# Softplus in one function of ScalarE with two more drives on GpSimd, and a short convolution read from PSUM

## The chip, the cores and the metric

The kernel runs as one program on all eight cores of a Trainium2 chip. Each of the four images goes to two cores. A core computes all layers for all tokens of its image by itself, except the last matmuls of the last layer, of which it makes half the output columns; the cores don't wait for each other. The metric is the device time of the slowest core in microseconds (us). The engines of a core are called PE (TensorE, matmuls), DVE (VectorE), ACT (ScalarE), POOL (GpSimd) and SP (SyncE, which issues transfers). SBUF is the on-chip memory, PSUM the banks into which PE writes.

## The reference, cut to what matters

Four layers follow one another. The change touches layer 0, a selective state-space model (Mamba) over 4096 tokens in two channel orders, and layer 3, a bidirectional one computed in chunks (SSD). All else (layer 1, the attention and the experts of layer 2, the experts of layer 3) stays as it is.

```python
# layer 0
dt = softplus(x_dbl[..., :dt_rank] @ W_dt.T + b_dt)
def step(h, inp):                       # one scan over tokens, 16 states a channel
    dt_t, B_t, C_t, u_t = inp
    dA = exp(dt_t[..., None] * A)                               # "fade"
    h = dA * h + (dt_t * u_t)[..., None] * B_t[:, None, :]      # scan; second term "drive"
    return h, einsum('bdn,bn->bd', h, C_t)                      # h * C is "seen", summed over n
# layer 3, forwards and backwards
z, xbc, dt = split(x @ in_proj)
xp = pad(xbc, K - 1)                                            # K = 4 taps
conv = sum(xp[:, i:i + l, :] * conv_w[:, i] for i in range(K)) + conv_b
xbc = silu(conv)                                                # xh, B and C
dt = softplus(dt + dt_bias)
y = ssd(xh, dt, A, B, C) + xh * D
yg = y * silu(z)
out = (yg * rsqrt(mean(yg * yg) + eps) * norm_w) @ out_proj
```

## The kernel before

Every engine has a program of its own, written by hand; they meet on semaphores. An engine works through its program in order, so a wait holds up all that stands behind it on that engine.

**Layer 0** (`build_mamba`) takes 8 tiles of 512 tokens in 2 channel orders, 16 runs. A run has 16 state steps, each over two halves of 128 channels. In a step ACT makes the fade (Exp of dt, L1046) into one of three PSUM banks of a ring, DVE makes the drive (dtu times B, L1115, from a PSUM copy `dtu_ps` of dt times u) and then two scans (L1127), POOL makes `seen` (L1207), and PE sums it over the states in PSUM (L941). The drives of states 2 and 7 (`POOL_DRIVES`) are made by POOL (L1171), four steps ahead. States and `seen` have four buffers, drives five. Between these stands the preparation of the next run: PE's projections and convolution into one bank `pre_ps` (L895, L904), ACT's Silu of u and the gate at step 2 with a table load on either side (L1006 to L1011), and the Softplus of the step sizes at steps 5 and 6. That Softplus is put together from other functions: Abs, Relu and two Exps a half on ACT (L1026 to L1034), a product on POOL (L1157, `small`), a Ln on ACT into a ring bank (L1039), a maximum on DVE (L1102, `top`), and a sum on POOL (L1163, `add_up`). Then POOL makes dtu (L1185, `times_u`), and at step 13 ACT copies it to `dtu_ps` (L991, `copy_dtu`). This copy waits until all drives of the run before are made, on DVE and on POOL, as there is one `dtu_ps`; at step 14 DVE makes the next run's drive of state 0 from it. The first run's Softplus is made in the preamble (`scalar_step`, `vector_step`).

**Layer 3** (`run_ssd`) has a loop over 16 tiles of 512 tokens, 8 a direction, of four chunks each. PE projects a tile two ahead into two PSUM banks in turn, in the order of `FILLS` (Z0, Z1, MS, X0, X1, BC, OUT): Z is the gate, X and BC what is convolved, MS the mean square, OUT the output projection. ACT copies each of X0, X1, BC from its bank to SBUF (`xbc`, L2331) and makes tap 0 (L2335); the bank is free after that. DVE adds taps 1 to 3 from `xbc` (L2464) and copies the last three columns to the other end for the next tile (L2452). ACT makes the Silus of Z, X, B and C in one group (L2345 to L2360). For each chunk PE makes the products of C and B and turns X and B (`chunk_in`, L2224 to L2227), later the states and outputs (`chunk_out`, L2236 to L2251); DVE, ACT and POOL make the operands between. Chunk 3 of a tile is finished inside the next tile, after which DVE adds the skip term (L2512, `skip`), POOL gates (L2626) and later multiplies by the rstd (L2639, `norm`), and PE projects (OUT, L2207). A stretch ahead of the loop (the prologue) makes the step sizes of all tiles.

The wait of the copy of dtu:

```python
def copy_dtu(r):
    wait_driven(act, NS * r)
    act.wait_ge(dtu_done, HALVES * (r + 1))
    nc.scalar.activation(dtu_ps[:], dtu[r % 2][:], ACT.Copy).then_inc(dtu_copied, 1)
```

## Time and profile before

| what | us |
| --- | --- |
| median of 3 runs (2231.38 to 2235.38) | 2232.52 |
| the profiled execution | 2223.83 |
| its span, slowest core (cores: 2210.3 to 2221.5) | 2221.5 |
| preamble and first layer norm, to about | 68 |
| layer 0's sixteen runs, about | 68 to 960 |
| layers 1 and 2, about | 960 to 1632 |
| layer 3's loop, about | 1690 to 2066 |

| busy, us | PE | DVE | ACT | POOL |
| --- | --- | --- | --- | --- |
| 100 to 960 (860 us, layer 0) | 720.91 | 846.94 | 561.96 | 792.18 |
| 1700 to 2100 (400 us, layer 3) | 326.24 | 321.94 | 321.44 | 204.62 |

The windows tell which engine is full in a stage. The listing by line gives the mean duration of an operation, which counts the part in which it overlaps its neighbour on the same engine. The timeline gives the start and the duration of one row, which can hold several equal operations (x3), and in brackets the idle time ahead of it with the engine that ended it. PEclk is the clock granted to PE as a share of full speed.

### The profile page before, as it was taken

Reading aid. Unit: us, or ns where it says so; the run is one execution under the profiler, and the core shown is the slowest. Engines: PE = TensorE matmul, PEld = TensorE weight load, DVE = VectorE, ACT = ScalarE, POOL = GpSimd, SP = SyncE. Lnnn points to the kernel's source line nnn. Section 1 sums busy time; section 2 is a strip of 40 time slices with the busy share of each in tenths; the row PEclk is TensorE's granted clock in tenths of the full one; section 3 lists DMA queues with packets and bytes.
Section 4 is the critical chain, followed back from the end, with each engine's and each line's share of the span. In section 5 each row is a group of like instructions: output and inputs, shape, how many; then the busy total and the mean of one; then the engine's idle time right before and its main releaser. Section 6 shows DMA issues by size and latency. Waiting matters only on the chain. (4 is left out here: it accounts for less than half of the span.)

```text
span 2221.5 us, 24046 instructions; the slowest of 8 cores (2210.3 to 2221.5 us)
## 1 busy us (share of the span) xinstructions
PE 1866.7 (84%) x6873; PEld 837.9 (38%) x6873; DVE 1728.3 (78%) x2390; ACT 1286.9 (58%) x2445; POOL 1154.6 (52%) x747
## 2 busy tenths in 40 slices
PE   7788888888888888678879999987876987888677
PEld 3333333333333333223334444433543544444343
DVE  4799999999999999956578888875027889988341
ACT  4666666666666666442255555544037888887410
POOL 1599999999999999955700000011002555554210
PEclk9999999999999999899889999989987899898889
DMA  4344444444444444400042000001923432331055
GB/s 86 130 150 151 152 149 152 151 152 151 153 152 153 153 153 153 151 1 1 1 142 70 1 1 1 1 0 58 305 54 91 109 91 76 103 97 48 0 177 147
DMA packets 87825, 225.92 MB, mean 102 GB/s; under 512 B 16678, under 2 KB 43022, under 8 KB 69262
## 3 DMA queue, kind: packets, MB, share of 16 engines
q1 hardware_dynamic: 86170, 224.38, 32.1%
q8 instruction: 55, 0.90, 0.2%
q14 instruction: 76, 0.62, 0.1%
...
## 5 line engine op out<-in xcount | busy, mean ns | idle before, releaser
L1207 POOL TENSOR_TENSOR m_seen<-m_state,m_c_wide 128x1024 f32<-128x1024 f32 x256 | 600.3, 2357 | 77.2 <-DVE m_state L1127 65.2
L1127 DVE TENSOR_TENSOR_SCAN m_state<-m_fade_ps,m_carried,m_driven 128x512 f32<-128x512 f32 x512 | 623.2, 1263 | 10.8 <-ACT m_fade_ps L1046 10.8
L941 PE MATMUL m_y_ps<-m_seen,k_ident 128*128 128x512 f32 x1024 | 508.4, 626 | 56.2 <-POOL m_seen L1207 56.1
L1046 ACT ACTIVATE m_fade_ps<-m_dt,m_decay 128x512 f32<-128x512 f32 x512 | 347.8, 687 | 283.1 <-DVE m_state L1127 281.2
L941 PEld LDWEIGHTS m_y_ps<-m_seen,k_ident 128*128 128x128 f32 x1024 | 194.0, 197 | 349.6 <-issue 231.4
L1115 DVE TENSOR_TENSOR m_driven<-m_dtu_ps,m_b_wide 128x1024 f32<-128x1024 f32 x224 | 267.7, 1201 | 5.0 <-ACT m_dtu_ps L991 4.1
L1584 ACT ACTIVATE at_weight<-at_score_ps,at_below 128x512 f32<-128x512 f32 x256 | 175.9, 687 | 147.3 <-PE at_score_ps L1544 115.6
L223 POOL TENSOR_TENSOR k_x<-k_x,f_raw 128x512 f32<-128x512 f32 x8 | 12.5, 1558 | 359.1 <-DVE f_raw L217 359.1
L904 PE MATMUL m_pre_ps<-l_normed,m_wconv_t 128*128 128x512 f32 x240 | 135.1, 660 | 65.2 <-ACT m_u L976 52.0
L1596 DVE TENSOR_TENSOR at_w_low<-at_weight,at_w_high 128x512 f16<-128x512 f32 x256 | 177.3, 692 | 8.8
L1594 DVE CAST at_w_high<-at_weight 128x512 f16<-128x512 f32 x256 | 109.1, 426 | 46.3 <-ACT at_weight L1584 16.9
L1542 PE MATMUL at_score_ps<-aq_q_low,aq_q_high 128*128 128x512 f16 x256 | 98.0, 383 | 6.4 <-POOL at_never L1520 6.4
L904 PEld LDWEIGHTS m_pre_ps<-l_normed,m_wconv_t 128*128 128x128 f32 x240 | 48.6, 211 | 135.1 <-ACT m_u L976 63.7
L1171 POOL TENSOR_TENSOR m_driven<-m_dtu,m_b_wide 128x1024 f32<-128x1024 f32 x32 | 75.3, 2353 | 44.5 <-POOLq L36 44.5
L1543 PE MATMUL at_score_ps<-aq_q_high,aq_q_low 128*128 128x512 f16 x256 | 98.0, 383 | 0.0
L1544 PE MATMUL at_score_ps<-aq_q_high 128*128 128x512 f16 x256 | 97.8, 382 | 0.0
L1558 PE MATMUL at_out_ps<-at_w_high,aq_v_high 128*128 128x512 f16 x256 | 97.0, 379 | 0.0
L1560 PE MATMUL at_out_ps<-at_w_high,aq_v_low 128*128 128x512 f16 x256 | 97.0, 379 | 0.0
L1563 PE MATMUL at_out_ps<-at_w_low,aq_v_high 128*128 128x512 f16 x256 | 97.0, 379 | 0.0
L2464 DVE SCALAR_TENSOR_TENSOR s_conv<-s_xbc,b_sbconv_w,s_conv 128x512 f32<-128x512 f32 x72 | 79.2, 1100 | 15.9 <-ACT s_conv L2335 14.2
L2609 POOL TENSOR_TENSOR s_xdd<-s_xdt,b_scalars 128x256 f32<-128x256 f32 x64 | 51.3, 802 | 73.3 <-DVE s_xdt L2477 73.1
L2368 ACT ACTIVATE s_seg_ps<-s_wide,b_scalars 128x128 f32<-128x128 f32 x256 | 78.4, 350 | 11.5 <-DMA s_pairs<-sf_rows 7.0
...
## 6 DMA issues: line engine op xcount, KB each, us to landing
...
```

Source lines behind the costliest of these rows:

```text
L904: last = nc.tensor.matmul(pre_ps[:], wconv_t[v][:, h, k, :], normed[:, bass.ds(t * TILE + k, TILE)], start=(k == 0), stop=(ends and t > 0))
L941: nc.tensor.matmul(y_ps[h][:], const.ident[:], seen[:, n % AHEAD, h, :], start=False, stop=(n == NS - 1)).then_inc(y_done, 1)
L1046: nc.scalar.activation(ring_bank("fade", q, n, h)[:], dt[q % 2][:, h, :], ACT.Exp, scale=decay[:, h, n:n + 1]).then_inc(fade_done, 1)
L1115: nc.vector.tensor_tensor(driven[:, s % DRIVES, :, :], dtu_ps[:], b_wide[g % 2][:, s % ROWS, :].unsqueeze(1).to_broadcast([CH, HALVES, TILE]),
L1127: nc.vector.tensor_tensor_scan(state[:, n % AHEAD, h, :], ring_bank("fade", q, n, h)[:], driven[:, s % DRIVES, h, :], carried[q % 2][:, h, ...
L1207: nc.gpsimd.tensor_tensor(seen[:, n % AHEAD, :, :], state[:, n % AHEAD, :, :], c_wide[g % 2][:, s % ROWS, :].unsqueeze(1).to_broadcast([CH ...
L1542: nc.tensor.matmul(score_ps[g % SCORES][:], q_high[:, keys], q_low[:, queries], start=True, stop=False)
L1543: nc.tensor.matmul(score_ps[g % SCORES][:], q_low[:, keys], q_high[:, queries], start=False, stop=False)
L1544: last = nc.tensor.matmul(score_ps[g % SCORES][:], q_high[:, keys], q_high[:, queries], start=False, stop=not at_diagonal)
L1584: nc.scalar.activation(weight[:, g % SLOTS, :], score_ps[g % SCORES][:], ACT.Exp, bias=below[:, 0:1], scale=1.0 / math.sqrt(CH), accum_out ...
L1594: nc.vector.tensor_copy(w_high[:, g % SLOTS, :], weight[:, g % SLOTS, :]).then_inc(w_split, 1)
L1596: nc.vector.tensor_tensor(w_low[:, g % SLOTS, :], weight[:, g % SLOTS, :], w_high[:, g % SLOTS, :], ALU.subtract).then_inc(w_done, 1)
```

## The change

In layer 0 ACT makes the step sizes with its own Softplus function. At step 5 it only takes the first half from the bank with the bias (Identity); at step 6 it loads the table, makes Softplus of both halves, and loads the table of Exp again. `small`, `top`, `add_up` and the Lns are gone, with them the ring places of the Lns. `times_u` moves from steps 10 and 11 to 8 and 9, and POOL makes the drives of states 2, 7, 10 and 15. The first run's step sizes are made likewise in the preamble, and layer 3's in its prologue.

In layer 3 the taps are read from the PSUM bank: ACT's tap 0 and DVE's taps 1 to 3 are cut to the columns whose source lies in the tile (`spans`), and the bank is free only after the last tap. The three columns at the tile's edge, which need the tile before, are made by POOL (`edges`, six small operations a tile) from three columns that ACT saves (`tails`). X1 and BC are projected one tile ahead instead of two, early in the tile.

```diff
-    SMALL_AT, TOP_AT, ADD_AT = (6, 7), (9, 10), (9, 10)
-    DTU_AT, POOL_LEAD, POOL_DRIVES = (10, 11), 4, (2, 7)
+    DTU_AT, POOL_LEAD, POOL_DRIVES = (8, 9), 4, (2, 7, 10, 15)
...
                         act.wait_ge(pre_filled, FILL[r, f"DT{h}"] + 1)
-                        nc.scalar.activation(soft[:, h, :], pre_ps[:], ACT.Abs, bias=dt_b[:, h:h + 1]).then_inc(soft_step, 1)
                         wait_past(act, dtu_done, HALVES * (r - 1))
-                        nc.scalar.activation(dt[b][:, h, :], pre_ps[:], ACT.Relu, bias=dt_b[:, h:h + 1]
-                                             ).then_inc(pre_drained, 1)
-                        nc.scalar.activation(soft[:, h, :], soft[:, h, :], ACT.Exp, scale=-1.0).then_inc(soft_step, 1)
-                        nc.scalar.activation(soft_small[:, h, :], soft[:, h, :], ACT.Exp, scale=-0.5).then_inc(soft_step, 1)
+                        if h == 0:
+                            nc.scalar.activation(dt[b][:, h, :], pre_ps[:], ACT.Identity, bias=dt_b[:, h:h + 1]
+                                                 ).then_inc(pre_drained, 1)
+                        else:
+                            act.wait_ge(pre_drained, FILL[r, "DT0"] + 1)
+                            nc.scalar.activation(dt[b][:, 0, :], dt[b][:, 0, :], ACT.Softplus).then_inc(dt_done, 1)
+                            nc.scalar.activation(dt[b][:, h, :], pre_ps[:], ACT.Softplus, bias=dt_b[:, h:h + 1]
+                                                 ).then_inc(dt_done, 1)
+                            nc.scalar.preload_act_table_set("natural_log_exp_and_others")
+                            act.wait_ge(dt_done, HALVES * (r + 1))
+                            act.sem_inc(pre_drained, 1)
...
+        CONVOLVED = ("X0", "X1", "BC")
+        ORDER = ("X1", "BC", "Z0", "Z1", "MS", "X0", "OUT")
...
             if what.startswith("OUT"):
                 return added, adds(t) + 1
+            if what in CONVOLVED:
+                return conv_done, convolved(t, what)
             return pre_drained, drains(t, what) + 1
...
                     chunk_in(t, k, 0)
+                    if after_this:
+                        prepare(t, "X1", t + 1, 1 - k)
                     if before:
                         chunk_out(t - 1, 1 - k, SUBS - 1)
                     chunk_in(t, k, 1)
+                    if after_this:
+                        prepare(t, "BC", t + 1, 1 - k)
                     chunk_out(t, k, 0)
...
-                    nc.scalar.activation(xbc[:, n, here:here + TILE], bank(t, k, what)[:], ACT.Copy).then_inc(pre_drained, 1)
...
+                    wait_past(act, halo_done, r)
+                    last3 = slice(0, EDGE) if way(r).back else slice(TILE - EDGE, TILE)
+                    nc.scalar.activation(tails[:, r % 2, n, :], bank(t, k, what)[:, last3], ACT.Copy).then_inc(tail_saved, 1)
+                    out, src = spans(r, 0)
+                    nc.scalar.activation(conv[:, n, out], bank(t, k, what)[:, src], ACT.Identity,
                                          bias=way(r).conv_b[:, n:n + 1], scale=way(r).conv_w[:, n, 0:1]).then_inc(tap0_done, 1)
...
                         nc.vector.scalar_tensor_tensor(
-                            out=conv[:, n, :], in0=xbc[:, n, tap(r, j):tap(r, j) + TILE], scalar=way(r).conv_w[:, n, j:j + 1],
-                            in1=conv[:, n, :], op0=ALU.mult, op1=ALU.add).then_inc(done, 1)
+                            out=conv[:, n, out], in0=bank(r - (2 if n == 0 else 1), 0, CONVOLVED[n])[:, src],
+                            scalar=way(r).conv_w[:, n, j:j + 1], in1=conv[:, n, out], op0=ALU.mult, op1=ALU.add
+                        ).then_inc(done, 1)
...
+                    for m in range(EDGE):
+                        nc.gpsimd.tensor_tensor(halo[m][:], tails[:, (r - 1) % 2, :, src],
+                                                w.conv_w[:, :, m:m + 1].to_broadcast([CH, CONV, width]), ALU.mult
+                                                ).then_inc(halo_step, 1)
...
                     fade(t, k, 3)
+                    if after_next:
+                        edges(t + 2)
                     if before:
                         norm(t - 1)
```

**POOL in layer 0,** from the drive of a run's state 7 on (`m_dtu1` is the next run's). Before:

```order
L1171 TENSOR_TENSOR m_driven<-m_dtu0,m_b_wide1 128x1024
L1207 TENSOR_TENSOR m_seen<-m_state,m_c_wide1 128x1024 x3
L1157 TENSOR_TENSOR m_soft_small<-m_soft_small,m_soft 128x512
L1207 TENSOR_TENSOR m_seen<-m_state,m_c_wide1 128x1024
L1157 TENSOR_TENSOR m_soft_small<-m_soft_small,m_soft 128x512
L1207 TENSOR_TENSOR m_seen<-m_state,m_c_wide0 128x1024 x2
L1163 TENSOR_TENSOR m_dt1<-m_dt1,m_soft_top 128x512
L1207 TENSOR_TENSOR m_seen<-m_state,m_c_wide0 128x1024
L1185 TENSOR_TENSOR m_dtu1<-m_dt1,m_u1 128x512
L1163 TENSOR_TENSOR m_dt1<-m_dt1,m_soft_top 128x512
L1207 TENSOR_TENSOR m_seen<-m_state,m_c_wide0 128x1024
L1185 TENSOR_TENSOR m_dtu1<-m_dt1,m_u1 128x512
```

After:

```order
L1108 TENSOR_TENSOR m_driven<-m_dtu0,m_b_wide1 128x1024
L1140 TENSOR_TENSOR m_seen<-m_state,m_c_wide1 128x1024 x3
L1108 TENSOR_TENSOR m_driven<-m_dtu0,m_b_wide0 128x1024
L1140 TENSOR_TENSOR m_seen<-m_state,m_c_wide1 128x1024
L1140 TENSOR_TENSOR m_seen<-m_state,m_c_wide0 128x1024
L1122 TENSOR_TENSOR m_dtu1<-m_dt1,m_u1 128x512
L1140 TENSOR_TENSOR m_seen<-m_state,m_c_wide0 128x1024
L1122 TENSOR_TENSOR m_dtu1<-m_dt1,m_u1 128x512
L1140 TENSOR_TENSOR m_seen<-m_state,m_c_wide0 128x1024 x2
L1108 TENSOR_TENSOR m_driven<-m_dtu0,m_b_wide1 128x1024
L1140 TENSOR_TENSOR m_seen<-m_state,m_c_wide1 128x1024 x3
```

`small` and `add_up` are gone, `times_u` stands earlier, and two more drives of the same run (`m_dtu0`) stand behind the `seen` of states 6 and 11.

**ACT in layer 0,** steps 5 and 6 of a run (`m_dt0` are the next run's step sizes). Before:

```order
L1026 ACTIVATE m_soft<-m_pre_ps,m_dt_b 128x512
L1028 ACTIVATE m_dt0<-m_pre_ps,m_dt_b 128x512
L1031 ACTIVATE m_soft<-m_soft 128x512
L1034 ACTIVATE m_soft_small<-m_soft 128x512
L1046 ACTIVATE m_fade_ps1<-m_dt1,m_decay 128x512
L1061 ACTIVATE m_carried1<-m_state 128x2x2
L1046 ACTIVATE m_fade_ps2<-m_dt1,m_decay 128x512
L1026 ACTIVATE m_soft<-m_pre_ps,m_dt_b 128x512
L1028 ACTIVATE m_dt0<-m_pre_ps,m_dt_b 128x512
L1031 ACTIVATE m_soft<-m_soft 128x512
L1034 ACTIVATE m_soft_small<-m_soft 128x512
L1046 ACTIVATE m_fade_ps0<-m_dt1,m_decay 128x512
```

After:

```order
L1008 ACTIVATE m_fade_ps1<-m_dt1,m_decay 128x512
L993 ACTIVATE m_dt0<-m_pre_ps,m_dt_b 128x512
L1008 ACTIVATE m_fade_ps2<-m_dt1,m_decay 128x512
L1020 ACTIVATE m_carried1<-m_state 128x2x2
L1008 ACTIVATE m_fade_ps0<-m_dt1,m_decay 128x512
L997 ACT_TABLE_LOAD
L997 ACTIVATE m_dt0<-m_dt0 128x512
L998 ACTIVATE m_dt0<-m_pre_ps,m_dt_b 128x512
L1000 ACT_TABLE_LOAD
L1008 ACTIVATE m_fade_ps1<-m_dt1,m_decay 128x512
```

The eight activations among four fades have become an Identity among fades and, ahead of the next fade, one piece of two table loads and two Softplus.

**PE in layer 3,** around the end of a tile (`s_y` is the OUT projection, `b_xh` into `s_pre_ps` those of X and BC, `s_turn_ps` chunk 0's inputs). Before:

```order
L2251 MATMUL s_y_ps0<-s_mix2,s_xdt0 64x128 x2
L2251 MATMUL s_y_ps1<-s_mix2,s_xdt0 64x128 x2
L2207 MATMUL s_pre_ps1<-b_xh,b_sfin_w 128x512
L2207 MATMUL s_pre_ps0<-b_xh,b_sfin_w 128x512
L2207 MATMUL s_pre_ps1<-s_y,b_sfout_w 128x512 x2
L2224 MATMUL s_turn_ps<-s_c_t0,s_b_t0 128x128
L2226 MATMUL s_turn_ps<-k_ident,s_xs0 128x128 x2
L2227 MATMUL s_turn_ps<-k_ident,s_b_t0 128x64
L2236 MATMUL s_state_ps<-s_xdd1,s_b_tok1 128x256
```

After:

```order
L2199 MATMUL s_y_ps0<-s_mix2,s_xdt0 64x128 x2
L2199 MATMUL s_y_ps1<-s_mix2,s_xdt0 64x128 x2
L2155 MATMUL s_pre_ps1<-s_y,b_sfout_w 128x512 x2
L2172 MATMUL s_turn_ps<-s_c_t0,s_b_t0 128x128
L2174 MATMUL s_turn_ps<-k_ident,s_xs0 128x128 x2
L2175 MATMUL s_turn_ps<-k_ident,s_b_t0 128x64
L2155 MATMUL s_pre_ps0<-b_xh,b_sfin_w 128x512
L2184 MATMUL s_state_ps<-s_xdd1,s_b_tok1 128x256
```

The projections of X1 and BC have left the place ahead of OUT; that of X1 now stands behind chunk 0's inputs, ahead of the last chunk's states.

## Rows read from the trace of the kernel before

**Rows 1.** Windows: us, busy PE, PEld, DVE, ACT, POOL (instructions), clock, DMA; one run.

```profile
512.80:568.30 55.50, 49.09 (x108) 19.58 (x107) 54.79 (x49) 37.81 (x63) 51.64 (x27) 0.96 0.43 152
```

**Rows 2.** Lines of layer 0, 100 to 960 us: busy us, mean ns, idle before.

```profile
L1127 DVE TENSOR_TENSOR_SCAN m_state<-m_fade_ps,m_carried,m_driven 128x512 f32<-128x512 f32 x496 | 603.4, 1262 | 8.5 <-ACT m_fade_ps L1046 8.5
L1207 POOL TENSOR_TENSOR m_seen<-m_state,m_c_wide 128x1024 f32<-128x1024 f32 x249 | 583.9, 2357 | 67.8 <-DVE m_state L1127 55.8 <-PE m_y_ps L941 8.3 <-issue 3.4
...
L1115 DVE TENSOR_TENSOR m_driven<-m_dtu_ps,m_b_wide 128x1024 f32<-128x1024 f32 x215 | 257.0, 1201 | 4.1 <-ACT m_dtu_ps L991 4.1
...
L1171 POOL TENSOR_TENSOR m_driven<-m_dtu,m_b_wide 128x1024 f32<-128x1024 f32 x30 | 70.6, 2353 | 0.0
...
L1157 POOL TENSOR_TENSOR m_soft_small<-m_soft_small,m_soft 128x512 f32<-128x512 f32 x29 | 37.2, 1282 | 0.0
...
L1102 DVE TENSOR_TENSOR m_soft_top<-m_fade_ps,m_soft_small 128x512 f32<-128x512 f32 x30 | 19.9, 662 | 0.0
...
L1006 ACT ACT_TABLE_LOAD x14 | 18.0, 1283 | 0.2
```

**Rows 3.** Timeline of DVE, layer 0: start, us, operation, [idle before and releaser].

```profile
511.24 1.22 DVE L1115 TENSOR_TENSOR m_driven<-m_dtu_ps,m_b_wide 128x1024 f32<-128x1024 f32 x1 [0.26 <-ACT m_dtu_ps L991]
...
533.85 3.63 DVE L1127 TENSOR_TENSOR_SCAN m_state<-m_fade_ps,m_carried,m_driven 128x512 f32<-128x512 f32 x3 [0.44 <-ACT m_fade_ps L1046]
...
566.80 1.22 DVE L1115 TENSOR_TENSOR m_driven<-m_dtu_ps,m_b_wide 128x1024 f32<-128x1024 f32 x1 [0.27 <-ACT m_dtu_ps L991]
```

**Rows 4.** Timeline of POOL, layer 0, the same run.

```profile
527.70 2.35 POOL L1207 TENSOR_TENSOR m_seen<-m_state,m_c_wide 128x1024 f32<-128x1024 f32 x1 [1.13 <-DVE m_state L1127]
530.02 2.50 POOL L1179 TENSOR_TENSOR m_gated<-m_gated,m_gate 128x512 f32<-128x512 f32 x2
...
537.11 6.98 POOL L1207 TENSOR_TENSOR m_seen<-m_state,m_c_wide 128x1024 f32<-128x1024 f32 x3
```

**Rows 5.** Timeline of ACT, layer 0, the same run.

```profile
510.18 1.03 ACT L991 ACTIVATE m_dtu_ps<-m_dtu 128x1024 f32<-128x1024 f32 x1 [0.22 <-POOL m_dtu L1185]
...
528.37 1.28 ACT L1006 ACT_TABLE_LOAD   x1
...
533.12 1.91 ACT L1046 ACTIVATE m_fade_ps<-m_dt,m_decay 128x512 f32<-128x512 f32 x3
```

**Rows 6.** Timeline of PE in the preamble.

```profile
53.51 2.07 PE L288 MATMUL ln_centred<-ln_in,k_center 128*128 128x512 f32 x2 [6.33 <-DVE ln_in L374]
```

**Rows 7.** Lines of layer 3, 1680 to 2110 us: the taps, backward direction.

```profile
L2464 DVE SCALAR_TENSOR_TENSOR s_conv<-s_xbc,b_sbconv_w,s_conv 128x512 f32<-128x512 f32 x72 | 79.2, 1100 | 15.9 <-ACT s_conv L2335 14.2
```

**Rows 8.** Timeline of DVE in layer 3's prologue.

```profile
1667.04 2.32 DVE L2464 SCALAR_TENSOR_TENSOR s_conv<-s_xbc,b_sfconv_w,s_conv 128x512 f32<-128x512 f32 x3
1669.28 0.42 DVE L2567 TENSOR_TENSOR s_y<-s_y,s_square 128x256 f32<-128x256 f32 x1
```

**Rows 9.** Timeline of DVE in layer 3's loop, one tile.

```profile
1786.19 1.41 DVE L2512 SCALAR_TENSOR_TENSOR s_y<-s_xs,b_sfd_skip,s_y_ps 128x512 f32<-128x512 f32 x2
...
1793.45 2.76 DVE L2464 SCALAR_TENSOR_TENSOR s_conv<-s_xbc,b_sfconv_w,s_conv 128x512 f32<-128x512 f32 x3
...
1809.15 1.21 DVE L2500 SCALAR_TENSOR_TENSOR s_state<-s_state,b_scalars,s_state_ps 64x64 f32<-64x64 f32 x4
1810.39 1.41 DVE L2512 SCALAR_TENSOR_TENSOR s_y<-s_xs,b_sfd_skip,s_y_ps 128x512 f32<-128x512 f32 x2
```

**Rows 10.** Timeline of ACT, the same tile.

```profile
1796.25 0.63 ACT L2356 ACTIVATE s_b_t<-s_conv 64x512 f32<-64x512 f32 x1 [0.17 <-DVE s_conv L2464]
```

**Rows 11.** Timeline of PE, the end of that tile.

```profile
1807.44 0.66 PE L2251 MATMUL s_y_ps<-s_mix,s_xdt 128*64 128x128 f32 x8
...
1813.08 1.12 PE L2207 MATMUL s_pre_ps<-b_xh,b_sfin_w 128*128 128x512 f32 x2
```

**Rows 12.** Windows of two tiles of layer 3 (columns as in the first group).

```profile
1762.30:1786.40 24.10, 23.04 (x93) 12.64 (x94) 21.08 (x46) 20.46 (x41) 13.28 (x13) 0.79 0.40 110
1810.50:1834.60 24.10, 18.95 (x92) 10.31 (x92) 21.57 (x46) 20.83 (x44) 13.15 (x13) 1.00 0.40 110
```

More of the change, by code:

```diff
@@ L1044, in decays @@
                         act.wait_ge(dt_done, HALVES * q + h + 1)
-                    wait_ring(act, "fade", q, n, h)
-                    nc.scalar.activation(ring_bank("fade", q, n, h)[:], dt[q % 2][:, h, :], ACT.Exp, scale=decay[:, h, n:n + 1]
+                    wait_ring(act, q, n, h)
+                    nc.scalar.activation(ring_bank(q, n, h)[:], dt[q % 2][:, h, :], ACT.Exp, scale=decay[:, h, n:n + 1]
                                          ).then_inc(fade_done, 1)
@@ L1051, in decays_at @@
                         n, h, q = k % STEPS // HALVES, k % HALVES, k // STEPS
-                        for half in range(HALVES):
-                            if h == 0 and n == TOP_AT[half] and q + 1 < RUNS:
-                                logs(q + 1, half)
                         decays(n, h, q)
@@ L1132, in step @@
                     s = q * NS + n
-                    r = q + 1
-                    for h in range(HALVES):
-                        if r < RUNS and n == TOP_AT[h]:
-                            top(r, h)
                     for ahead in DRIVE_AT[n][:1]:
@@ L2066, in place, with spans, edge @@
         return way(t).place(t % NT)
-    def tap(r, k):
-        return TAPS - 1 - k if way(r).back else k
+    EDGE = TAPS - 1
+    def spans(r, k):
+        shift = EDGE - k
+        late, early = slice(shift, TILE), slice(0, TILE - shift)
+        return (early, late) if way(r).back else (late, early)
+    def edge(r):
+        return slice(TILE - EDGE, TILE) if way(r).back else slice(0, EDGE)
     with Part(nc, "s") as part:
-        xbc = part.sb("xbc", [CH, CONV, TILE + TAPS - 1])
+        tails = part.sb("tails", [CH, 2, CONV, EDGE])
+        halo = [part.sb(f"halo{k}", [CH, CONV, EDGE - k]) for k in range(EDGE)]
         conv = part.sb("conv", [CH, CONV, TILE])
@@ L2113, in run_ssd @@
         early = [b[:].rearrange("p h (k c) -> p (h k) c", k=2) for b in (y, square)]
-        dt, a, e, small, log, da, run = [
-            early[n // 4][:, n % 4, :].rearrange("p (d s h) -> p d s h", d=DIRS, s=CHUNKS) for n in range(7)]
+        dt, da, run = [
+            early[0][:, n, :].rearrange("p (d s h) -> p d s h", d=DIRS, s=CHUNKS) for n in range(3)]
         rows_out = early[1][:, 3, :].rearrange("p (d c) -> p d c", d=DIRS)
@@ L2141, in drains, with convolved @@
         def drains(t, what):
-            return sum(1 for _, w in FILLS[:FILLS.index((t, what))] if not w.startswith("OUT"))
+            return sum(1 for _, w in FILLS[:FILLS.index((t, what))] if not w.startswith("OUT") and w not in CONVOLVED)
+        def convolved(t, what):
+            n = CONVOLVED.index(what)
+            return CONV * (t + (2 if n == 0 else 1)) + n + 1
         def adds(t):
@@ L2291, in _ @@
                 pe.wait_ge(loaded, 16 * loads_small)
-                for what in ("X0", "X1"):
-                    prepare(-2, what, 0, 0)
+                prepare(-2, "X0", 0, 0)
+                prepare(-1, "X1", 0, 0)
                 pe.wait_ge(made, MADE)
@@ L2313, in _ @@
                 last.then_inc(rows_turned, 1)
-                for what in ("X0", "X1"):
-                    prepare(-1, what, 1, 1)
-                prepare(-1, "BC", 1, 1)
+                for what in ("Z0", "Z1"):
+                    prepare(-1, what, 0, 0)
+                prepare(-1, "X0", 1, 1)
                 pe.wait_ge(prepared, 2)
@@ L2325, in taken @@
                 def taken(t, k, what, n):
-                    r = t + 2
-                    if n == 0:
-                        wait_past(act, tail_done, r + 1)
+                    r = t + (2 if n == 0 else 1)
                     wait_past(act, pre_filled, fill(t, what) + 1)
-                    here = 0 if way(r).back else TAPS - 1
-                    nc.scalar.activation(xbc[:, n, here:here + TILE], bank(t, k, what)[:], ACT.Copy).then_inc(pre_drained, 1)
-                    wait_past(act, pre_drained, drains(t, what) + 1)
                     wait_past(act, silu_done, SILUS * r)
-                    nc.scalar.activation(conv[:, n, :], xbc[:, n, tap(r, 0):tap(r, 0) + TILE], ACT.Identity,
+                    wait_past(act, halo_done, r)
[3 more added lines that the diff above has]
+                    nc.scalar.activation(conv[:, n, out], bank(t, k, what)[:, src], ACT.Identity,
                                          bias=way(r).conv_b[:, n:n + 1], scale=way(r).conv_w[:, n, 0:1]).then_inc(tap0_done, 1)
@@ L2417, in _ @@
                 taken(-2, 0, "X0", 0)
-                taken(-2, 0, "X1", 1)
+                taken(-1, 0, "X1", 1)
                 act.wait_ge(heads_kept, 1)
                 nc.scalar.activation(minus_a, heads[:, 1], ACT.Exp).then_inc(minus_done, 1)
-                act.wait_ge(dt_step, 2)
-                nc.scalar.activation(e, a, ACT.Exp).then_inc(e_done, 1)
-                act.wait_ge(e_done, 1)
-                nc.scalar.activation(small, e, ACT.Exp, scale=-0.5).then_inc(small_done, 1)
-                nc.scalar.activation(log, e, ACT.Ln, bias=almost_one).then_inc(log_done_dt, 1)
-                taken(-2, 0, "BC", 2)
+                act.wait_ge(dt_step, 1)
+                nc.scalar.activation(dt, dt, ACT.Softplus).then_inc(softened, 1)
+                taken(-1, 0, "BC", 2)
                 silus(-1, 0)
```

196 lines of the change are left out of this document (65 added, 131 removed).

## The prediction

> **What bounds the kernel now.** The profiled execution has a span of 2221.5 us and took 2223.83; the median of the runs shown is 2232.52, 8.7 more, so a sum of savings made on the trace is taken from the median. I read the windows by stage first, then the lines of each stage, then the timelines of the engine that is busy throughout. Layer 0 repeats 16 runs of 16 state steps, one run every 566.80 − 511.24 = 55.56 us [rows 3]. In one run DVE is busy 54.79 of 55.5 us, POOL 51.64, PE 49.09 and ACT 37.81 [rows 1]: DVE is the bound, POOL 3 us behind it. DVE's work there is 32 scans, 14 drives and 2 `top` maxima [rows 2]; it stands still only twice a run, 0.26 us ahead of the next run's first drive (for ACT's copy of dtu) and 0.44 us behind ACT's Silu block [rows 3]. In layer 3 a tile takes 1810.39 − 1786.19 = 24.20 us from skip to skip [rows 9], and no engine is full: DVE is busy 21 to 21.6 of 24.1 us, PE 19 to 23, ACT 20.5 [rows 12]. There a loop of waits sets the period: DVE's taps, ACT's Silus of b_t and c_t, PE's chunk 0, POOL's gating and norm, the rstd, PE's OUT and chunk 3, DVE's state and again the skip.
>
> **Layer 0: the period of a run.** Neighbouring operations overlap, so listed means must be scaled. DVE's 32 × 1.263 + 14 × 1.201 + 2 × 0.662 = 58.55 stand for 54.79 busy [rows 1, 2], .078 an operation: a scan is worth 1.185, a drive 1.12, a `top` .585. POOL's overlap is about .04: `seen` 2.32 (6.98 for three [rows 4]), a drive 2.31, a 128x512 operation 1.24. The change takes two drives and two `top` from DVE: 54.79 − 2.24 − 1.17 = 51.4. POOL gains two drives and loses `small` and `add_up`, four 128x512 operations: 51.64 + 4.62 − 4.96 = 51.3. The two engines would be level, and with DVE's present 0.7 of stalls [rows 3] the run would take 52.1.
>
> There is a new wait, though. ACT's copy of dtu into PSUM, and behind it DVE's drive of the next run's state 0, wait for all drives of the old run, now those of states 10 and 15 on POOL too; the listing shows state 15's drive behind the `seen` of state 11. The last place at which POOL waits for DVE is `seen` of state 2, after 1.13 us idle [rows 4]. From its start POOL runs through to the drive's end: 10 `seen` 23.2, 3 drives 6.93, gating 2.5 [rows 4], times_u 2.5, so 35.1; with the copy's 1.03 [rows 5] and .1 of passing on, 36.2. DVE has from its scans of state 2 to that drive 11 pairs of scans 26.07, 8 drives 8.96 and the Silu stall .44: 35.5. So DVE waits some .9 (before: .26, [rows 3]), and the period is 51.4 + .44 + .9 = 52.7, a gain of 2.86. By POOL's bound from below it is no less than 51.3 (gain 4.2); should POOL run without a gap and the copy be late by another .5, 53.2 (gain 2.3).
>
> **Layer 0: ACT's new block.** Eight activations and two Lns a run become an Identity, two Softplus and two table loads in one piece. A table load takes 1.283 us here, 14 of them alike [rows 2]. Softplus isn't in the trace; other 128x512 functions take .62 to .69 [rows 2, 5], and I take .69, so the block is 1.28 + .69 + .69 + 1.28 less overlaps, 3.8. The Silu block beside it takes 533.12 − 528.37 = 4.75 and stalls DVE .44 [rows 3, 5], hence the three fade banks cover 4.3 and the new block hides, with .5 to spare. At twice the price of an activation, 1.4, the block is 5.3 and the stall 1.0, most of which the .9 of waiting for dtu swallows, since POOL sets that. The Lns' two ring banks go, which only frees fades.
> The row for one load is 1.283 us, and a Silu block with two loads and three activations ends in 4.75 [rows 5]. The Trainium skill ("ScalarE: Activation LUTs", What ACT_TABLE_LOAD costs) puts a switch at some 2.66 us with a drain behind the load; by it the new block would be an estimated 6.6 and each run 1.4 us longer, but the Silu block would then take over 7, which the trace doesn't show.
>
> **Layer 0: sum.** 15 runs × 2.86 = 42.9; the last run, with no successor, gains two drives, 2.2. In the preamble DVE loses the eight Softplus helpers of the first run, while PE waits 6.33 us there for DVE [rows 6]; between 1 and 6.3 I take 4, as DVE's work in that place is mostly this. Together 49.
>
> **Layer 3: taps.** Nine taps a tile on DVE now cost 1.10 us with both inputs in SBUF [rows 7], but .77 each where POOL is idle (2.32 for three, [rows 8]). The nearest DVE operation with one input in PSUM is the skip, 1.41 for two [rows 9]: I take .70, bounds .68 and .80. Six taps stand between the skip's end, 1787.5, and the end of the BC taps, 1793.45 + 2.76 = 1796.2: 8.7 us, which falls to about 6.9. But a bank is now held until its last tap, so the fill for Z1 waits for BC's taps: 1.12 for the two matmuls [rows 11], .1, and .5 for Z1's Silu ahead of b_t's. That puts b_t's Silu at 8.6 to 8.7 us behind the skip; now it starts at 1796.25, 8.74 behind [rows 10]. This gain is eaten.
> PSUM as a source costs nothing against a copy by these rows (.70 to .77). The Trainium skill ("VectorE: DVE Perf Modes", Rules for kernel authors) says of work on a matmul's output: accept the plain rate from PSUM, or copy first "if you'll do many ops"; the errata table on the same page has 62 cycles more for a PSUM source, which over nine taps would be an estimated .6 us a tile, 8 us in all.
>
> **Layer 3: PE's order.** X1's fill moves behind chunk 0's inputs, thus ahead of chunk 3's last matmuls, and BC's ahead of chunk 0's. Chunk 3's matmuls end at 1807.44 + .66 = 1808.1 now, and DVE uses them at 1809.15 [rows 9, 11]: the slack of 1.05 is about the added 1.12. At full clock the tile stays at 24.2. But PE now has some 6.6 us of each tile on the loop (OUT, chunk 0's inputs, X1, chunk 3, Z1). Its work takes 18.95 us a tile at a granted clock of 1.00 and 23.04 at .79, and today both tiles last 24.1 [rows 12]. Over 13 such windows, between these two in clock, PE's mean is 20.4, 8% above the fast one; 8% of 6.6 is .5 a tile, 13 tiles 6.5. ACT drops three copies and adds three narrow ones; POOL's six edge operations a tile are narrow and stand ahead of norm, where it waits for the rstd anyway. In the prologue three small DVE operations of .42 [rows 8] leave the chain: −1.2. Layer 3: +5.
>
> **Sum:** −49 + 5 = −44; 2232.5 − 44 = 2188 (2180 on the profiled execution's scale).
>
> **The rivals.**
> A (this forecast, .50): 2181 to 2196, for a period of 52.3 to 53.0 and layer 3 between 0 and +8.
> B (.20): layer 3's tiles shorten by 1 to 2.4 us, as Z1's Silu is hidden or the 2 us of shorter taps [rows 9] come through elsewhere; 14 tiles × 1 to 2.4 = 14 to 33 on top: 2155 to 2174. For it: DVE loses 3 us of busy time a tile. Against: DVE isn't the bound there [rows 12].
> C (.15): layer 0's run is 53.5 to 54.2, by a Softplus block of 6 us or more, or POOL's drive of state 15 later than worked out; 15 × .8 to 1.5 = 12 to 22 back: 2200 to 2210. The skill's drain would end here. Against: [rows 5].
> D (.11): PE or ACT in the loop is later by 1.5 to 3 us a tile (X1's fill, Z1, the held bank): +20 to +40: 2206 to 2226.
> E (.04), slower than before: PE's matmuls lie on layer 3's loop and the granted clock stays at the lower of its levels, 1.2 GHz, through it, as PE waits more. Then 18.95 of work doubles to 38, 14 more than the 24.1 that now hold it [rows 12]: over 13 tiles +180 at the worst. It outweighs layer 0's 49 from 3.8 us a tile, that is 6.6 us of PE work on the loop at .63 of full speed; the clock in the windows of before lay between .79 and 1.00.
> That the change doesn't do what it says, by the listings, is no case here.
>
> **How the numbers follow.** The likeliest is A, 2188. C and D above and B below hold .46; the range from 2164 to 2206 leaves out about half of B, most of D, and E. Faster by over 0.2% (4.5 us, about what a measurement tells from no change) holds A, B, C and all of D but its end: .95; within 0.2% .01; slower .04.
>
> **What would show each step.** Layer 0: drives a run on DVE 12 and on POOL 4; the run's period 52.7; the first drive of a run waiting about .9 for the dtu copy, which waits for POOL's drive; no stall behind the Softplus block, whose length is 3.8. Layer 3: taps at .70; Z1's Silu ahead of b_t's with a wait on PE; tiles of 24.2 where the clock is 1.00 and up to 25 where it is .8. The forecast is wrong if the block stalls DVE by more than 1 us, if POOL isn't at 51 of 52.7, or if tiles of layer 3 leave 24 to 25 us.

## The result, and the profile after

The changed kernel takes 2195.32 us (median of 4 runs, 2192.56 to 2200.29), the kernel before 2231.95: 36.6 us less, a ratio of 0.987 with a 95% interval of 0.9844 to 0.9897. The profiled execution took 2192.56, its span is 2190.8. The stages, each the median over the eight cores of the difference between starts in their timelines (first scan, end of the last scan, DVE's first operation in layer 3's prologue, first and last skip), tell where the time went. Medians of columns don't add up exactly; the spans of the two profiled executions differ by 31.5 us, the medians of 4 runs each by 36.6.

| us | to the first scan | layer 0's runs | layers 1 and 2 | layer 3's prologue | its loop | rest | span |
| --- | --- | --- | --- | --- | --- | --- | --- |
| before | 69.7 | 889.0 | 701.3 | 50.1 | 356.5 | 149.1 | 2215.8 |
| after | 62.1 | 852.6 | 702.0 | 49.9 | 367.8 | 148.2 | 2184.3 |
| difference | -7.6 | -36.4 | +0.7 | -0.2 | +11.3 | -0.9 | -31.5 |
| predicted | -4 | -45.1 | 0 | -1.2 | +6.5 | 0 | -44 |

**Layer 0.** The windows of two runs after (columns as in [rows 1]): one of 53.0 us and one of 54.2.

```profile
485.70:538.70 53.00, 49.33 (x109) 19.68 (x108) 51.39 (x45) 36.83 (x59) 51.28 (x25) 0.98 0.44 160
431.45:485.65 54.20, 45.31 (x95) 17.27 (x94) 51.36 (x44) 36.07 (x58) 51.35 (x25) 0.95 0.43 159
```

The page's costliest groups have DVE's drives and POOL's, 192 and 64, that is 12 and 4 a run:

```profile
L1067 DVE TENSOR_TENSOR m_driven<-m_dtu_ps,m_b_wide 128x1024 f32<-128x1024 f32 x192 | 230.2, 1199 | 18.6 <-ACT m_dtu_ps L959 17.6
...
L1108 POOL TENSOR_TENSOR m_driven<-m_dtu,m_b_wide 128x1024 f32<-128x1024 f32 x64 | 150.7, 2354 | 37.9 <-POOLq L36 37.9
```

The work per run is what was worked out: DVE 51.39 (51.4), POOL 51.28 (51.3). The timelines of the first of these runs on DVE, POOL and ACT (start, us, operation, idle before and releaser):

```profile
485.65 1.22 DVE L1067 TENSOR_TENSOR m_driven<-m_dtu_ps,m_b_wide 128x1024 f32<-128x1024 f32 x1 [1.17 <-ACT m_dtu_ps L959]
...
508.26 3.63 DVE L1079 TENSOR_TENSOR_SCAN m_state<-m_fade_ps,m_carried,m_driven 128x512 f32<-128x512 f32 x3 [0.44 <-ACT m_fade_ps L1008]
...
530.33 7.15 DVE L1079 TENSOR_TENSOR_SCAN m_state<-m_fade_ps,m_carried,m_driven 128x512 f32<-128x512 f32 x6
538.65 1.23 DVE L1067 TENSOR_TENSOR m_driven<-m_dtu_ps,m_b_wide 128x1024 f32<-128x1024 f32 x1 [1.17 <-ACT m_dtu_ps L959]
...
532.86 2.35 POOL L1140 TENSOR_TENSOR m_seen<-m_state,m_c_wide 128x1024 f32<-128x1024 f32 x1 [0.36 <-DVE m_state L1079]
535.17 2.34 POOL L1108 TENSOR_TENSOR m_driven<-m_dtu,m_b_wide 128x1024 f32<-128x1024 f32 x1
...
516.12 1.28 ACT L997 ACT_TABLE_LOAD   x1
517.41 0.63 ACT L997 ACTIVATE m_dt<-m_dt 128x512 f32<-128x512 f32 x1
517.95 0.67 ACT L998 ACTIVATE m_dt<-m_pre_ps,m_dt_b 128x512 f32<-128x512 f32 x1
518.64 1.28 ACT L1000 ACT_TABLE_LOAD   x1
519.93 1.96 ACT L1008 ACTIVATE m_fade_ps<-m_dt,m_decay 128x512 f32<-128x512 f32 x3
...
537.59 1.03 ACT L959 ACTIVATE m_dtu_ps<-m_dtu 128x1024 f32<-128x1024 f32 x1 [1.12 <-issue]
```

From drive to drive it is 538.65 - 485.65 = 53.00 us, where [rows 3] had 55.56. The stall behind the Silu block is the same .44; the wait for the copy of dtu grew from .26 to 1.17. Read it backwards: the copy at 537.59 starts .08 behind the end of POOL's drive (535.17 + 2.34; its row says issue, but its program makes it wait for this drive), the drive follows `seen` of state 11 (532.86), and this one waited .36 us for DVE's scan. The Softplus block lies between 516.12 and 519.93, 3.81 us, and DVE shows no stall there. The Trainium skill ("ScalarE: Activation LUTs", What ACT_TABLE_LOAD costs) adds a drain of some 1.38 us to a load; the trace doesn't agree, as 1.29 us after a load's start the next activation runs, both times.

Six of the 14 full runs take 54.1 to 54.2 instead. One of them on PE, ACT and DVE:

```profile
442.23 1.23 PE L863 MATMUL m_pre_ps<-l_normed,m_wgate_t 128*128 128x512 f32 x2 [2.38 <-ACT m_u L944]
443.26 3.51 PE L909 MATMUL m_y_ps<-m_seen,k_ident 128*128 128x512 f32 x4
...
446.81 1.08 ACT L954 ACTIVATE m_gated<-m_y_ps 128x512 f32<-128x512 f32 x2 [1.75 <-PE m_y_ps L909]
...
455.26 3.63 DVE L1079 TENSOR_TENSOR_SCAN m_state<-m_fade_ps,m_carried,m_driven 128x512 f32<-128x512 f32 x3 [1.67 <-ACT m_fade_ps L1008]
```

PE had waited 2.38 us for ACT's u, its sums of y then took 3.51 us (1.88 in the other runs), ACT's copy of y waited 1.75 for them, and its next fades came so late that DVE stood still for 1.67 us. PE waits 2.37 to 2.40 us there in ten of the 14 runs; in six of them the clock fell, in four it didn't, and what decides that is not shown. The granted clock of the sums, and of a place in layer 3 that comes next, by windows:

```profile
443.30:446.70 3.40, 3.40 (x5) 0.96 (x3) 3.40 (x4) 1.27 (x2) 3.37 (x2) 0.52 0.60 217
...
1806.20:1808.20 2.00, 2.00 (x4) 0.97 (x4) 1.42 (x4) 0.37 (x1) 1.24 (x2) 0.50 0.82 290
```

**Layer 3.** A tile on DVE, PE and ACT:

```profile
1797.62 1.41 DVE L2446 SCALAR_TENSOR_TENSOR s_y<-s_xs,b_sfd_skip,s_y_ps 128x512 f32<-128x512 f32 x2
...
1803.62 2.32 DVE L2397 SCALAR_TENSOR_TENSOR s_conv<-s_pre_ps,b_sfconv_w,s_conv 128x510 f32<-128x510 f32 x3
...
1822.82 1.41 DVE L2446 SCALAR_TENSOR_TENSOR s_y<-s_xs,b_sfd_skip,s_y_ps 128x512 f32<-128x512 f32 x2
...
1802.51 2.07 PE L2155 MATMUL s_pre_ps<-b_xh,b_sfin_w 128*128 128x512 f32 x2 [2.12 <-DVE s_conv L2397]
...
1806.15 2.07 PE L2155 MATMUL s_pre_ps<-b_xh,b_sfin_w 128*128 128x512 f32 x2
...
1809.80 1.12 PE L2155 MATMUL s_pre_ps<-s_square_sum,k_mean 128*128 128x512 f32 x2
...
1808.26 0.60 ACT L2290 ACTIVATE s_gate<-s_pre_ps 128x512 f32<-128x512 f32 x1 [1.69 <-PE s_pre_ps L2155]
1808.76 0.62 ACT L2301 ACTIVATE s_b_t<-s_conv 64x512 f32<-64x512 f32 x1
```

The tile grew from 24.20 [rows 9] to 1822.82 - 1797.62 = 25.20 us. From the skip's end (1799.0) to the end of BC's taps (1803.62 + 2.32 = 1805.9) it takes 6.9 us, as forecast. But Z1's matmuls behind them take 2.07 us, in every tile, and not 1.12 [rows 11]: PE stood still for 2.12 us ahead of Z0's fill, and in the window of Z1's fill the granted clock is 0.50, which is 1.2 GHz. ACT waits 1.69 us for Z1, and b_t's Silu starts 9.7 us behind the skip's end, not 8.7 [rows 10]. In the preamble PE's wait of 6.33 us [rows 6] has shrunk to two small ones:

```profile
48.84 1.12 PE L288 MATMUL ln_centred<-ln_in,k_center 128*128 128x512 f32 x2 [0.89 <-DVE ln_in L374]
...
51.23 1.12 PE L288 MATMUL ln_centred<-ln_in,k_center 128*128 128x512 f32 x2 [0.42 <-DVE ln_in L374]
```

That is 5.0 us less of waiting. Another 2.5 come from the matmuls behind the wait, the ten records of the layer norm: before, PE was busy with them for 7.39 us at a granted clock of 0.61 (53.50 to 60.90), after, for 4.92 us at 1.00 (48.80 to 54.20).

One thing about the times that follow: in part of the runs a pair of cores shows a lower granted clock in the attention, which no kernel here touches (0.91 against 0.99 in the trace with two drives), and takes some 25 to 30 us more, so the stages decide where a median is lifted by it.

### The profile page after: what moved, and what is told of

The parts are those of the page before. It is cut to its first block and busy times, and to the rows that moved or that the text cites. A ratio compares the mean times of both kernels' runs of the same rounds, so it can differ in the third digit from the quotient of the medians.

```text
span 2190.8 us, 23879 instructions; the slowest of 8 cores (2179.6 to 2190.8 us)
## 1 busy us (share of the span) xinstructions
PE 1867.6 (85%) x6873; PEld 847.9 (39%) x6873; DVE 1622.8 (74%) x2299; ACT 1244.6 (57%) x2365; POOL 1142.1 (52%) x803
## 5 line engine op out<-in xcount | busy, mean ns | idle before, releaser
L909 PE MATMUL m_y_ps<-m_seen,k_ident 128*128 128x512 f32 x1024 | 500.8, 619 | 42.3 <-POOL m_seen L1140 42.3
L1067 DVE TENSOR_TENSOR m_driven<-m_dtu_ps,m_b_wide 128x1024 f32<-128x1024 f32 x192 | 230.2, 1199 | 18.6 <-ACT m_dtu_ps L959 17.6
L223 POOL TENSOR_TENSOR k_x<-k_x,f_raw 128x512 f32<-128x512 f32 x8 | 12.5, 1557 | 356.8 <-DVE f_raw L217 356.8
L1108 POOL TENSOR_TENSOR m_driven<-m_dtu,m_b_wide 128x1024 f32<-128x1024 f32 x64 | 150.7, 2354 | 37.9 <-POOLq L36 37.9
L872 PE MATMUL m_pre_ps<-l_normed,m_wconv_t 128*128 128x512 f32 x240 | 127.0, 625 | 29.4 <-ACT m_u L944 23.1
L2434 DVE SCALAR_TENSOR_TENSOR s_state<-s_state,b_scalars,s_state_ps 64x64 f32<-64x64 f32 x248 | 69.2, 279 | 62.5 <-PE s_y_ps L2199 56.5
L2530 POOL TENSOR_TENSOR s_xdd<-s_xdt,b_scalars 128x256 f32<-128x256 f32 x64 | 39.3, 614 | 83.6 <-DVE s_xdt L2411 83.6
```

Source lines behind the costliest of these rows:

```text
L872: last = nc.tensor.matmul(pre_ps[:], wconv_t[v][:, h, k, :], normed[:, bass.ds(t * TILE + k, TILE)], start=(k == 0), stop=(ends and t > 0))
L909: nc.tensor.matmul(y_ps[h][:], const.ident[:], seen[:, n % AHEAD, h, :], start=False, stop=(n == NS - 1)).then_inc(y_done, 1)
L1067: nc.vector.tensor_tensor(driven[:, s % DRIVES, :, :], dtu_ps[:], b_wide[g % 2][:, s % ROWS, :].unsqueeze(1).to_broadcast([CH, HALVES, TILE]),
L1108: nc.gpsimd.tensor_tensor(driven[:, s % DRIVES, :, :], dtu[q % 2][:], b_wide[g % 2][:, s % ROWS, :].unsqueeze(1).to_broadcast([CH, HALVES, ...
```

## The experiments

All times stand beside runs of the kernel before on the same chip, where its median was 2220.7 to 2222.6; for the four added matmuls there is no such time, and the stages alone are compared. Stages and spans are medians over the cores, as above.

**Layer 0's part alone:** the changed kernel with `run_ssd` as it was before.

> Layer 0 and its preamble as changed, layer 3 as it was before. If layer 3's part costs what the trace after shows (a tile 25.13 us in place of 24.15, and some 2 us more ahead of the loop), this kernel takes 14 to 16 us less than the changed one: about 2180, with tiles of 24.1 to 24.2. If layer 3's longer tile comes from something that layer 0's part brings along (a warmer chip, a lower clock), the tile stays at 25 and the time at 2195. By the prediction's sum (layer 3 +5) it would be 2190.

Layer 0's runs 852.9 us, the loop of layer 3 356.9, the span 2173.8, which is 10.5 below the changed kernel; the lowest run took 2181.99, the ratio is open (0.9886, 0.9747 to 1.0025). That is less than the 14 to 16 expected: the stretch ahead of the loop, put at some 2 us, costs nothing by the medians. Most tiles are back at 24.0 to 24.2: layer 3's loss is its own.

**Layer 3's part alone:** the kernel before with the new `run_ssd`.

> The kernel before with layer 3's part of the change alone (taps from PSUM, edges on POOL, PE's new order, the prologue's Softplus). If the two parts simply add, layer 3's costs the 1 us a tile and 1 to 3 us ahead of the loop that the trace after shows: tiles of 25.1, Z1's two matmuls at 2.08 us in most tiles, 14 us slower than before. By the prediction's step it would be 5 slower; if the shorter taps pay where layer 0 hasn't changed, faster.

Ratio 1.0068 (1.0041 to 1.0095), 2231.93 to 2252.01 against 2220.69: slower, by 11 in the lowest run. The loop takes 369.0, 12.5 more than before, with Z1's fill at 2.07 or 2.08 in all tiles of the slowest core. The parts add up: the gain is all from layer 0 and the preamble.

**Two drives on POOL, as before,** with the new Softplus:

```diff
-    DTU_AT, POOL_LEAD, POOL_DRIVES = (8, 9), 4, (2, 7, 10, 15)
+    DTU_AT, POOL_LEAD, POOL_DRIVES = (8, 9), 4, (2, 7)
```

> The changed kernel with POOL making only the drives of states 2 and 7, as before. DVE then has 14 drives: 53.6 us of work a run, .44 behind the Silu block and .26 for the copy, so a period of 54.3, 1.3 a run more than the changed kernel: 2215, and the two drives are worth 20 us of the gain while Softplus itself is worth 1.2 us a run. If the drives brought nothing (POOL being as full as DVE), the period stays at 53 and the time at 2195.

The runs take 2205.4 to 2236.1, the lowest four within 2210.4; the ratio over all is 0.9995 (0.995 to 1.0039) and tells little. Layer 0's runs take 869.4, 16.8 more than with four drives and 19.6 less than before. A run is 54.02 (54.3 was expected), without any wait for the copy, or 54.7 to 55.2 where the sums of y are late, eight of 14 on the slowest core. There the sums take 1.88 at full clock but start late: the clock had fallen further ahead, behind a wait of PE of 3.7 us at the convolution (granted clock 0.50 from 489.90 to 495.30). So in an undisturbed run Softplus alone is worth 55.56 - 54.02 = 1.54 us a run, more than the 1.17 of the two `top`, as the wait of .26 goes too; the two drives free 2.24 on DVE and bring 1.02, since 1.17 come back as the wait.

**The drive of state 15 ahead of `seen` of state 11:**

```diff
+                    early = (s + POOL_LEAD) % NS == NS - 1 and s + POOL_LEAD < RUNS * NS
+                    if early:
+                        drive(s + POOL_LEAD)
                     pool.wait_ge(scan_done, HALVES * (s + 1))
...
-                    if by_pool(s + POOL_LEAD) and s + POOL_LEAD < RUNS * NS:
+                    if by_pool(s + POOL_LEAD) and s + POOL_LEAD < RUNS * NS and not early:
```

> The changed kernel, with POOL's drive of state 15 ahead of its seen of state 11 instead of behind it. Theory: DVE's wait of 1.17 us a run is a chain from the scan of state 11 over POOL's seen and drive (4.7 us) and ACT's copy (1.03); with the drive ahead of seen it starts some 2.7 us earlier and the wait goes: period 51.8 to 52.0 in place of 53.0, 17 us less in all (2178). Rival: POOL, at 51.3 us of work a run, is the bound itself; then the wait only moves to another place (seen or a scan's wait for a buffer) and the period stays at 52.7 to 53.

Ratio 0.9756 (0.9727 to 0.9784); the lowest runs took 2164.5 and 2167.4. POOL and DVE in its timeline:

```profile
528.85 2.37 POOL L1108 TENSOR_TENSOR m_driven<-m_dtu,m_b_wide 128x1024 f32<-128x1024 f32 x1
531.17 6.98 POOL L1143 TENSOR_TENSOR m_seen<-m_state,m_c_wide 128x1024 f32<-128x1024 f32 x3
...
544.87 3.63 DVE L1079 TENSOR_TENSOR_SCAN m_state<-m_fade_ps,m_carried,m_driven 128x512 f32<-128x512 f32 x3 [0.44 <-ACT m_fade_ps L1008]
...
596.62 3.63 DVE L1079 TENSOR_TENSOR_SCAN m_state<-m_fade_ps,m_carried,m_driven 128x512 f32<-128x512 f32 x3 [0.44 <-ACT m_fade_ps L1008]
```

The drive at 528.85 stands ahead of three `seen`, and on DVE only the .44 behind the Silu block is left: 596.62 - 544.87 = 51.75 us, in nearly all runs. Layer 0 takes 827.3, 25.3 less than in the changed kernel, not 17: the runs of 54.2 are gone as well. POOL's 51.3 us of work were not the bound; the wait was a chain of single steps across three engines, DVE, POOL and ACT.

**PE kept at work in layer 0:** four, then two matmuls a run that add zeros to y, ahead of Z0's projection at step 0. A matmul of these counts as two in the rows (the two added ones are the x4 of L926).

```diff
+                    if n == 0 and q:
+                        for m in range(4):      # two in the second kernel
+                            nc.tensor.matmul(y_ps[m % 2][:], nothing[:], normed[:, 0:TILE],
+                                             start=False, stop=False)
                     prepare(n, q + 1)
```

> The changed kernel with four extra matmuls a run in layer 0, put ahead of the projection of Z0 at step 0, where PE waits 2.38 us for ACT's u; they add a matrix of zeros to y. The copy's wait of 1.17 us a run stays. Theory: in 6 of 14 runs PE's wait lets the granted clock fall, the sums of y behind it take 2.6 to 3.5 us in place of 1.88, ACT's copy of y waits 1.6 to 1.75 for them, and its fades are late by 1.2: then with PE at work these runs are gone and all take 53.0 (layer 0 some 7 us shorter than in the changed kernel). Rival: the late sums come from POOL or from the order of the work, not from the clock; then runs of 54.1 to 54.2 stay, or all become longer by the added 1.7 us of PE work.

> As with four extra matmuls in layer 0, with two. Four took 3.6 us in a wait of 2.38: the sums of y fell to 1.88 us in all runs, but ACT waited .85 for them and the runs were 53.31. Two take 1.7 to 1.9 us and fit into the wait. Theory of the clock: sums of y at 1.88 in all runs, ACT no longer waits for them, and all runs take 53.0. Rival: what helped was the later start of Z0's projection and not the clock; then some runs stay at 54.1.

With four the sums of y behind them took 1.88 us where they were 2.6 to 3.5 before, but the added work took 3.6, ACT waited .85 for it, and the runs were 53.31, not the 53.0 expected (two to five a core took 54.7 to 55.0): layer 0 at 854.8, no gain. With two, on PE and DVE, and by the window:

```profile
488.60 1.88 PE L926 MATMUL m_y_ps<-l_normed,m_nothing 128*128 128x512 f32 x4
491.14 1.13 PE L865 MATMUL m_pre_ps<-l_normed,m_wgate_t 128*128 128x512 f32 x2 [0.66 <-ACT m_u L950]
492.11 1.88 PE L911 MATMUL m_y_ps<-m_seen,k_ident 128*128 128x512 f32 x4
...
502.94 3.63 DVE L1085 TENSOR_TENSOR_SCAN m_state<-m_fade_ps,m_carried,m_driven 128x512 f32<-128x512 f32 x3 [0.44 <-ACT m_fade_ps L1014]
...
533.34 1.23 DVE L1073 TENSOR_TENSOR m_driven<-m_dtu_ps,m_b_wide 128x1024 f32<-128x1024 f32 x1 [1.18 <-ACT m_dtu_ps L965]
```

```profile
488.60:494.00 5.40, 4.72 (x11) 1.62 (x9) 5.40 (x5) 3.50 (x6) 5.38 (x4) 1.00 0.09 30
```

The clock is 1.00, the sums take 1.88, all runs take 53.0, and layer 0 takes 845.2, 7.4 less than in the changed kernel, with the copy's wait of 1.18 still there (one run, 2180.88, beside 2221.33). So the late sums of the changed kernel come from the clock that falls while PE waits. That wait is in part the copy's: with the early drive, where the copy's wait is gone, PE waits 1.14 there and not 2.38, and its sums take 1.88 in every run.

**PE kept at work in layer 3:** eight small matmuls ahead of Z0's projection and four ahead of Z1's (the x8 of L2216 below), into columns of y that are overwritten later.

```diff
+                def warm(t, times):
+                    cols = chunk(way(t).sub(SUBS - 1), CH)
+                    for _ in range(times):
+                        nc.tensor.matmul(y_ps[0][:, cols], const.ident[:], xh[:, 0:CH], start=True, stop=True)
...
                     if after_this:
+                        warm(t, 8)
                         prepare(t, "Z0", t + 1, 1 - k)
...
                     if after_this:
+                        warm(t, 4)
                         prepare(t, "Z1", t + 1, 1 - k)
```

> The changed kernel with 8 extra small matmuls ahead of Z0's projection and 4 ahead of Z1's in layer 3, at the two places where PE now waits for DVE's taps; they write columns of y that are overwritten later. Theory: PE's wait lets the granted clock fall, so Z1's two matmuls take 2.08 us in place of 1.12, and that is the 1 us by which the tile grew. Then Z1's fill is back at 1.12 to 1.2, the tile at 24.2 or less, the time 13 us less (2182). Rival: the clock isn't the cause, the bank held until the last tap is; then the tile stays at 25.1 or grows by the added work (0.6 to 1.2 us).

PE, with Z1's fill in the second row, then DVE, then the window from the first added matmul on:

```profile
1817.74 1.16 PE L2216 MATMUL s_y_ps<-b_xh,k_ident 128*128 128x128 f32 x8
1819.17 1.12 PE L2155 MATMUL s_pre_ps<-b_xh,b_sbin_w 128*128 128x512 f32 x2 [0.28 <-DVE s_conv L2404]
...
1786.71 1.41 DVE L2453 SCALAR_TENSOR_TENSOR s_y<-s_xs,b_sfd_skip,s_y_ps 128x512 f32<-128x512 f32 x2
...
1810.80 1.41 DVE L2453 SCALAR_TENSOR_TENSOR s_y<-s_xs,b_sfd_skip,s_y_ps 128x512 f32<-128x512 f32 x2
...
1813.40:1821.00 7.60, 7.18 (x43) 5.04 (x39) 6.80 (x15) 6.46 (x14) 5.27 (x8) 1.00 0.41 149
```

Z1's fill takes 1.12 us in every tile, the tile 1810.80 - 1786.71 = 24.09, as most; the loop takes 356.0, 11.8 less than in the changed kernel, the span 2170.8. The lowest run took 2177.24, the ratio over all is 0.9913 (0.9873 to 0.9953). Z0's fill starts as far behind the skip as in the changed kernel (4.89 us), so its order and the held bank are as they were. More work on PE gave the time back: the whole loss of layer 3 is the clock in that place.

**Z1's Silu behind those of B and C,** at the clock as it is:

```diff
-                    z(1)
                     wait_past(act, conv_done, CONV * (r + 1))
...
+                    z(1)
                     nc.scalar.preload_act_table_set("natural_log_exp_and_others")
```

> The changed kernel with one edit: the Silu of Z1 behind those of B and C. Theory: the low clock after PE's wait delays not only Z1's two matmuls but also the ten of chunk 1 and the mean square behind them, which end within .1 us of ACT's table load now; so ACT gets through its Silus some 1.8 us earlier and then waits for the mean square: the tile stays at 24.9 to 25.1. Rival: Z1's Silu alone is what grew the tile; then it falls to 23.3 to 24.2.

One run, 2216.71. The loop takes 361.7, the tiles 24.7 to 24.8 in the mean: .4 less than 25.1. Neither forecast holds: it is more of a gain than the theory had and less than the rival's. ACT shows what is left:

```profile
1807.62 1.28 ACT L2305 ACT_TABLE_LOAD   x1
1810.17 0.69 ACT L2335 ACTIVATE s_logv<-s_pre_ps,k_eps 128x512 f32<-128x512 f32 x1 [1.27 <-PE s_pre_ps L2155]
```

After the table load it waits 1.27 us for PE's mean square, which stands behind Z1's fill and chunk 1 at the low clock.

**The versions that beat both.** First the early drive with layer 3 as before, then the early drive, the added matmuls of layer 3 and the late Silu of Z1 in one.

> Layer 0 as changed, with POOL's drive of state 15 ahead of the seen of state 11; layer 3 as it was before. The two gains are in different stages and add: runs of 51.8 us, tiles of 24.1, and 38 us less than the changed kernel: 2147 to 2153 where the kernel before takes 2221 (a ratio of .967 to .970).

> The changed kernel with three edits: POOL's drive of state 15 ahead of the seen of state 11, the extra matmuls that keep PE's clock up in layer 3, and the Silu of Z1 behind those of B and C. With the clock up, Z1's fill ends 1.2 us behind the last tap and ACT waits .56 for it; behind B and C it is hidden. Theory: tiles of 23.5, so 8 us less than with layer 3 as before: 2140 to 2147, a ratio of .963 to .967. Rival: PE's chunk 1 and mean square end last in that place, or OUT waits for PE instead; then tiles of 24.0 and no gain over layer 3 as it was before.

The first: ratio 0.9729 (0.9693 to 0.9765), 2153.18 to 2167.95, layer 0 827.2, the loop 358.9: the median span, 2147.7, lies within the 2147 to 2153 that were expected, the times of the slowest core above them. The second: 0.9672 (0.9611 to 0.9733), 2139.95 to 2142.67 and one run of 2167.09, layer 0 826.8, the loop 345.6, the span 2135.4. Its tile on DVE, and Z1's Silu, which no longer waits:

```profile
1807.95 1.41 DVE L2456 SCALAR_TENSOR_TENSOR s_y<-s_xs,b_sfd_skip,s_y_ps 128x512 f32<-128x512 f32 x2
...
1831.53 1.40 DVE L2456 SCALAR_TENSOR_TENSOR s_y<-s_xs,b_sbd_skip,s_y_ps 128x512 f32<-128x512 f32 x2
...
1795.74 0.60 ACT L2300 ACTIVATE s_gate<-s_pre_ps 128x512 f32<-128x512 f32 x1
```

1831.53 - 1807.95 = 23.58 us, as the theory had it. Against 2220.69 this is 79 us less, twice the gain of the change.

## Why the prediction was right, and where it failed

- **The time:** 2188 was forecast, 2164 to 2206 the range; 2195.3 came, inside A's 2181 to 2196 but at its edge. The likeliest case, faster by layer 0 with a loss in layer 3, is what happened, with two terms too favourable by 9 and 5 us and one, the preamble, too small by 4. A's own bounds didn't hold: the mean run was 53.5 us and not 52.3 to 53.0, layer 3's loop lost 11.3 and not up to 8. That the time still fell into A is in part luck, as the preamble gave 4 us back.
- **The work of layer 0** (51.4 on DVE, 51.3 on POOL): right within .02.
- **"POOL runs through to the drive's end":** this step failed. POOL waited .36 for the scan of state 11, so the chain starts there: `seen`, drive, copy, 5.8 us, against 4.7 us of DVE's scans of states 12 and 13. The wait was 1.17, not .9, the run 53.0, not 52.7: 15 x .3 = 4.5 us of the 8.7 that layer 0 lacked. The sum as written, 36.2 against 35.5, gives .7 to .8 and not .9; POOL's .36 on top makes the 1.17. The early drive shows it: with the chain cut, the runs fall to 51.76.
- **What the new wait holds up besides DVE** was not followed to PE. While DVE, and ACT behind it, wait 1.2 us more, PE gets ahead and waits longer for u; the clock falls, and six runs are 1.2 us longer: some 7 us, shown by the two added matmuls (-7.4). Before, four runs were longer by .57 each, 2.3 us that the period of 55.56 leaves out: there too the clock had fallen, and stayed low for longer than in the other runs, but further ahead, behind a wait of PE of 3.4 to 3.9 us at the convolution; the last sums ran at full clock, only late. 4.5 + 7 - 2.3 is about the 8.7.
- **The Softplus block:** 3.81 for 3.8, no stall; the rival of a dear table load fell.
- **The preamble:** 7.6 for 4. Even the upper bound, 6.3, was too low: 5.0 us of PE's wait were for these helpers, and the matmuls behind it, 2.5 us shorter at full clock, weren't in the sum.
- **Layer 3's taps and Z1:** .746 us a tap in place of .70, inside the bounds; the surcharge for a source in PSUM, an estimated .6 us a tile in the prediction, doesn't show, as a tap takes .75 from PSUM and .75 from SBUF where POOL stands still; the end of BC's taps and Z1's place on the chain were right. "At full clock the tile stays at 24.2": with PE kept at work it is 24.1.
- **"8% of 6.6 is .5 a tile"** failed as a size. The clock was taken as a mean over the tile; it fell just where the chain passes, behind the new wait on PE: 2.07 for 1.12, .95 to 1.0 a tile, 13 tiles, 11 to 12 us for 6.5. By the prediction's own sign, tiles that leave 24 to 25 us, this step was wrong: most took 25.04 to 25.21.
- **The prologue's -1.2** didn't show (-0.2 by the medians; cores differ by more than that). Why was not tried.
- **E's mechanism** (the clock at its lower level while PE waits) is the right one at the wrong size: it holds for some 7 us of a tile (mean clock .86 over 25.2 us), not for all of it.
